# Two-block transformer kernel: full values in PSUM, low parts taken from there, double-buffered feed-forward inputs

**Trace summary.** The page is one execution under the profiler, slowest core; times in us unless marked ns, Lnnn a source line. Parts: engine busy times, 40 slices in busy tenths (PEclk is TensorE's granted clock), DMA queues, the critical chain, the costliest instruction groups (busy, mean ns, idle before and its releaser), DMA issues.

```text
span 546.3 us, 9012 instructions
## 1 busy us (share of the span) xinstructions
PE 496.1 (91%) x3004; PEld 332.2 (61%) x3004; DVE 388.5 (71%) x615; ACT 290.7 (53%) x509; POOL 168.5 (31%) x355
## 2 busy tenths in 40 slices
PE   3677899899998999989988898899999979999996
PEld 3354444334533454334333797798988968898986
DVE  3288688978789867888874639869777997637443
ACT  2312567667576755777675545235444744253452
POOL 4135476301003100757810254223051253031200
PEclk9988899899999999999999899999999999999999
DMA  8946025332133432442010600000000000101011
GB/s 294 253 109 136 20 41 143 91 64 57 41 78 77 78 78 52 91 93 41 1 58 23 212 1 1 1 2 0 0 0 1 1 1 2 40 0 38 0 40 38
DMA packets 17248, 31.38 MB, mean 57 GB/s; under 512 B 1856, under 2 KB 7744, under 8 KB 16448
## 3 DMA queue, kind: packets, MB, share of 16 engines
q1 hardware_dynamic: 17216, 30.97, 22.5%
HBM read 11.83 MB, written 2.10 MB: 25 GB/s over the span
## 4 chain that ended last, share of the span: by engine, by line
PE 70%; DVE 14%; ACT 7%; issue 4%; DMA 2%; POOL 1%; SPq 0%; DVEq 0%; ACTq 0%; POOLq 0%
PE bank L1252 49%; PE banks L1252 16%; DVE STK L1076 3%; ACT PT L885 2%; DVE MX L1069 2%; PE banks L370 2%; DVE XN L378 1%; DVE STAT L345 1%; PE bank L1325 1%; DVE XH L363 1%; DMA PT<-in_wmod 1%; ACT STK L954 1%; ACT AO L920 1%; DMA STK<-STK 1%; DVE XN L376 1%
## 5 line engine op out<-in xcount | busy, mean ns | idle before, releaser
L1252 PE MATMUL bank<-STK 128*128 128x256 f32 (+1 forms) x1024 | 203.1, 329 | 10.9 <-ACT PT L885 8.6
L1252 PEld LDWEIGHTS bank<-STK 128*128 128x128 f32 (+1 forms) x1024 | 140.5, 190 | 87.9 <-ACT PT L885 64.4
L1069 DVE TENSOR_REDUCE MX<-banks 128x2 f32<-128x1024 f32 x128 | 154.7, 1221 | 21.6 <-PE banks L1252 20.8
L885 ACT ACTIVATE PT<-bank 128x512 f32<-128x512 f32 x256 | 139.1, 597 | 55.2 <-PE bank L1252 53.5
L1076 DVE TENSOR_TENSOR STK<-PT,STK 128x512 fp32r<-128x512 f32 (+1 forms) x68 | 57.6, 851 | 63.0 <-ACT STK L954 62.8
L1252 PE MATMUL banks<-XN,STK 128*128 128x512 f32 x384 | 101.5, 403 | 0.7 <-ACT STK L954 0.4
L1252 PE MATMUL banks<-STK 64*128 64x512 f32 x256 | 96.8, 472 | 1.8 <-DMA STK<-STK 1.4
L947 ACT ACTIVATE PT<-banks,VEC_SB 128x512 f32<-128x512 f32 x64 | 44.1, 689 | 98.4 <-PE banks L1252 95.7
L1252 PEld LDWEIGHTS banks<-XN,STK 128*128 128x128 f32 x384 | 68.7, 190 | 17.1 <-ACT STK L954 3.9
L1252 PE MATMUL bank<-PT,AO 128*32 128x512 f32 x512 | 68.8, 610 | 0.0
L355 POOL TENSOR_SCALAR VE<-MV 128x4 f32<-128x4 f32 x16 | 7.5, 468 | 148.9 <-DVE MV L349 148.9
(11 more groups left out here) (123 smaller groups left out, 509.5 us busy)
## 6 DMA issues: line engine op xcount, KB each, us to landing
STK<-STK SPq DMA_DIRECT2D x64, 256.0 KB, 4.2
PT<-in_wmod SPq DMA_DIRECT2D x1, 2560.0 KB, 12.4
X<-in_x SPq DMA_DIRECT2D x4, 512.0 KB, 13.3
WRAW<-in_w SPq DMA_DIRECT2D x2, 1024.0 KB, 6.5
PT<-in_w SPq DMA_DIRECT2D x2, 1024.0 KB, 8.2
out_y<-X SPq DMA_DIRECT2D x8, 256.0 KB, 2.2
WRAW<-in_wqkv SPq DMA_DIRECT2D x1, 768.0 KB, 6.9
PT<-in_wmod SPq DMA_DIRECT2D x1, 512.0 KB, 5.7
```

Of the source, the lines that this page charges most:

```text
L885: a.activation(PTV[:, kt, j, :], bank[4 + j % 2], ACT.Exp, scale=SCALE).then_inc(exp_done, 1)
L1069: v.reduce_max(MX[:, (s // 4) % 2, :, (s // 2) % 2, 2 * (s % 2) + half], PS1[:, 2 * half:2 * half + 2, :], AX_X).then_inc(s1_free, 1)
L1252: return nc.tensor.matmul(out_, lhsT, rhs, start=start, stop=stop, skip_group_check=True)
```

**Starting point.**

| what | value |
|---|---|
| time, median of 3 runs | 547.69 us (547.53 to 548.01) |
| the profiled execution: time, span | 549.06 us, 546.3 us |
| busy over the span: TensorE, VectorE, ScalarE, GpSimd | 496.1, 388.5, 290.7, 168.5 us |
| 318.00 to 546.30 us: TensorE, VectorE, ScalarE busy, of 228.30 us | 216.39, 155.50, 104.29 us |
| granted clock in that stretch | 1.00 |

**Reference program.**

```python
# block 0: attention, then feed-forward
x = residual + (out @ wo + bo)
residual = x
xn = _modulate(_layernorm(x, ln2_w, ln2_b), shift_f, scale_f)
h = jax.nn.gelu(xn @ w1 + b1, approximate=False)
x = residual + (h @ w2 + b2)
# block 1: a state-space layer (s5), then feed-forward
y_mod = _ln(y) * (1 + scale_a[:, None]) + shift_a[:, None]
y = y + gate_a[:, None] * _s5(y_mod, ...)
y_norm = _ln(y) * (1 + scale_c[:, None]) + shift_c[:, None]
y_mod = y_norm * (1 + scale_ff[:, None]) + shift_ff[:, None]
h = jax.nn.gelu(y_mod @ W1 + b1)
return y + gate_ff[:, None] * (h @ W2 + b2)
```

**Patch.** ScalarE writes the high part first and then the full value back into the same PSUM bank, for the hidden values (HH), the feed-forward inputs (XN) and the s5 inputs (XN2). VectorE subtracts with the full value read from PSUM; the casts of the XN and XN2 inputs by VectorE go, as do HF and XNF2. XN has two buffers, used in turn by frame, and the next frame's inputs are made one step earlier on ScalarE in frames that carry s5, and inside the frame on VectorE. An up product waits for the low part of the step two before (`h_lo`), where it waited for the high part (`h_hi`). The second layer's weights are split in four chunks at four places of frames 3 and 4. All frames are written out, without loops.

```diff
-        XNF2 = sb("XNF2", [P, KT, S])
-        XN = sb("XN", [P, 2, KT, S], F32R)
+        XN = sb("XN", [P, 2, 2, KT, S], F32R)
...
-            frame(0, 0, False, True, True)
-            with engine.Fori(1, B - 1) as f:
-                frame(f, 0, True, True, True)
...
+            for f in range(FRAMES):
+                frame(f, f // B, 1 <= f <= B, f < FRAMES - 1, f < B)
...
+        LATER_W = {(B - 1, 5): (1, 0), (B - 1, 7): (2, 0), (B, 0): (1, 1), (B, 2): (2, 1)}
...
-            def xnf_out(f, layer):
+            def xn_out(f, layer):
 
                 ln, b = (1, 3)[layer], ffn_batch(f, layer)
                 for k in range(KT):
                     act.wait_ge(ffn["t_full"], 2 * f + (k + 1))
-                    act.wait_ge(xn_ready, 2 * f + (2 * B + k - 1))
-                    a.activation(XNF[:, k, :], bank[T_BANK + k], ACT.Identity, bias=ab(ln, 1, k, b),
-                                 scale=ab(ln, 0, k, b)).then_inc(ffn["xnf"], 1)
+                    t, bias, scale = bank[T_BANK + k], ab(ln, 1, k, b), ab(ln, 0, k, b)
+                    a.activation(XN[:, f % 2, 0, k, :], t, ACT.Identity, bias=bias, scale=scale)
+                    a.activation(t, t, ACT.Identity, bias=bias, scale=scale).then_inc(ffn["xnf"], 1)
...
                     act.wait_ge(n["up_full"], FT * f + (ft + 1))
-                    if positive(f) or ft >= 2:
-                        act.wait_ge(n["h_lo"], FT * f + (ft - 1))
                     func, b1 = ((ACT.Gelu, "b1_0"), (ACT.Gelu_apprx_tanh, "b1_1"))[layer]
-                    a.activation(HF[:, ft % 2, :], bank[UP_BANK + ft % 2], func, bias=vec(b1, ft))
...
-                    a.activation(HH[:, ft, :], bank[UP_BANK + ft % 2], func, bias=vec(b1, ft)).then_inc(n["h_hi"], 1)
+                    up = bank[UP_BANK + ft % 2]
+                    a.activation(HH[:, ft, :], up, func, bias=vec(b1, ft))
+                    a.activation(up, up, func, bias=vec(b1, ft)).then_inc(n["h_hi"], 1)
...
-                    if with_next and ft == (7 if with_s5 else 5):
-                        xnf_out(f + 1, 1 if new_layer else layer)
...
+                    if with_next and ft == (6 if with_s5 else 5):
+                        xn_out(f + 1, (f + 1) // B)
+                    if (f, ft) in LATER_W:
+                        which, c = LATER_W[f, ft]
...
-            def xn_split(f):
-
+            def xn_lo(f):
 
                 for k in range(KT):
                     dve.wait_ge(ffn["xnf"], 2 * f + (k + 1))
-                    xn_split_dve(dve, f + B, k, XNF, xn_part, xn_hi, xn_ready)
+                    lo_of(XN[:, f % 2, 1, k, :], bank[T_BANK + k], XN[:, f % 2, 0, k, :]).then_inc(xn_ready, 1)
...
                     if kind == "tail" and s == 3:
-                        xn_split(0)
+                        xn_lo(0)
...
-                        xn_split_dve(dve, j, k, XNF2, xn2_part, s5["xn_hi"], s5["xn_ready"])
+                        lo_of(XN2[:, k, 1, :], bank[T_BANK + k], XN2[:, k, 0, :]).then_inc(s5["xn_ready"], 1)
...
-                    lo_of(HL[:, ft, :], HF[:, ft % 2, :], HH[:, ft, :]).then_inc(ffn["h_lo"], 1)
+                    lo_of(HL[:, ft, :], bank[UP_BANK + ft % 2], HH[:, ft, :]).then_inc(ffn["h_lo"], 1)
...
-                if with_next:
-                    xn_split(f + 1)
-                new_layer = isinstance(f, int) and f == B - 1
-                if new_layer:
-                    w1_lo(1, RAW1, False)
+                    if with_next and ft == (7 if with_s5 else 6):
+                        xn_lo(f + 1)
+                    before = (f, ft - 1) if ft > 0 else (f - 1, FT - 1)
+                    if before in LATER_W:
+                        later_w_lo(*LATER_W[before])
                 residual(f, layer)
...
-                if new_layer:
-                    w2_lo(1, RAW2, False)
...
                 if positive(f) or ft >= 2:
-                    pe.wait_ge(ffn["h_hi"], FT * f + (ft - 1))
+                    pe.wait_ge(ffn["h_lo"], FT * f + (ft - 1))
                 parts(bank[UP_BANK + ft % 2], [(lambda p, k=k: W1P[:, p, k, ft * P:(ft + 1) * P],
-                                                lambda q, k=k: XN[:, q, k, :]) for k in range(KT)])\
+                                                lambda q, k=k: XN[:, f % 2, q, k, :]) for k in range(KT)])\
                     .then_inc(ffn["up_full"], 1)
```

More of the change, by code:

```diff
@@ L201, in cond_seq_kernel @@
         T1, T2, ROT, STATE = (PT[:, S * i:S * (i + 1)] for i in range(4))
-        HF = PT[:, 2048:3072].rearrange("p (s t) -> p s t", s=2)
         CYF = PT[:, 3072:4096].rearrange("p (m t) -> p m t", m=2)
@@ L381, in xn_part @@
         def xn_part(p, k):
-            return XN[:, p, k, :]
-        def xn2_part(p, k):
-            return XN2[:, k, p, :]
+            return XN[:, 0, p, k, :]
+        LATER_W = {(B - 1, 5): (1, 0), (B - 1, 7): (2, 0), (B, 0): (1, 1), (B, 2): (2, 1)}
         def alone(engine, semaphore, value):
@@ L921, in frame @@
                     if kind == "tail" and s == 3:
-                        xnf_out(0, 0)
+                        xn_out(0, 0)
             frame(0, "first")
@@ L957, in ffn_frame @@
                     if with_s5 and ft == 2:
+                        if j > 0:
+                            act.wait_ge(s5["out_full"], 2 * j)
                         for k in range(KT):
                             act.wait_ge(s5["t_full"], 2 * j + (k + 1))
-                            a.activation(XNF2[:, k, :], bank[T_BANK + k], ACT.Identity, bias=ab(2, 1, k, j),
-                                         scale=ab(2, 0, k, j)).then_inc(s5["xnf"], 1)
+                            t, bias, scale = bank[T_BANK + k], ab(2, 1, k, j), ab(2, 0, k, j)
+                            a.activation(XN2[:, k, 0, :], t, ACT.Identity, bias=bias, scale=scale)
+                            a.activation(t, t, ACT.Identity, bias=bias, scale=scale).then_inc(s5["xnf"], 1)
                     if with_s5 and ft == 3:
@@ L971, in ffn_frame @@
                             a.activation(CYP[:, m, 0, :], CYF[:, m, :], ACT.Copy).then_inc(s5["cy_hi"], 1)
-                    if with_next and ft == (7 if with_s5 else 5):
-                        xnf_out(f + 1, 1 if new_layer else layer)
-                if new_layer:
[L976 to L981, removed]
-                if new_layer:
[L983 to L987, removed]
+                    if with_next and ft == (6 if with_s5 else 5):
+                        xn_out(f + 1, (f + 1) // B)
+                    if (f, ft) in LATER_W:
+                        which, c = LATER_W[f, ft]
+                        act.wait_ge(s_raw1, 32)
+                        if which == 1:
+                            act.wait_ge(n["up_full"], FT * (B - 1) + WN * (c + 1))
+                            at = slice(c * WN * P, (c + 1) * WN * P)
+                            a.activation(W1P[:, 0, :, at], RAW1.rearrange("p (k n) -> p k n", k=KT)[:, :, at], ACT.Copy)\
+                                .then_inc(n["w1_hi"], 1)
+                        else:
+                            if c == 0:
+                                act.wait_ge(n["down_ft"], (FT - 1) * (B - 1) + WN)
+                            else:
+                                act.wait_ge(n["down_full"], 2 * B)
+                            at = slice(c * WN, (c + 1) * WN)
+                            a.activation(W2P[:, 0, at, :], RAW2.rearrange("p (f n) -> p f n", f=FT)[:, at, :], ACT.Copy)\
+                                .then_inc(n["w2_hi"], 1)
                 if isinstance(f, int) and f == 0:
@@ L1076, in lo_of, with w1_0 @@
                 return v.tensor_tensor(to, raw, hi.bitcast(F32), ALU.subtract)
-            def w1_lo(layer, raw, with_hi):
+            def w1_0(raw):
                 for c in range(W_CHUNKS):
                     at, k_n = slice(c * WN * P, (c + 1) * WN * P), raw.rearrange("p (k n) -> p k n", k=KT)
-                    if with_hi:
-                        copy_hi(W1P[:, 0, :, at], k_n[:, :, at]).then_inc(ffn["w1_hi"], 1)
-                    dve.wait_ge(ffn["w1_hi"], W_CHUNKS * layer + c + 1)
+                    copy_hi(W1P[:, 0, :, at], k_n[:, :, at]).then_inc(ffn["w1_hi"], 1)
+                    dve.wait_ge(ffn["w1_hi"], c + 1)
@@ L1085, in w1_lo, with w2_0 @@
                     lo_of(W1P[:, 1, :, at], k_n[:, :, at], W1P[:, 0, :, at]).then_inc(ffn["w1_lo"], 1)
-            def w2_lo(layer, raw, with_hi):
+            def w2_0(raw):
                 for c in range(W_CHUNKS):
                     at, f_n = slice(c * WN, (c + 1) * WN), raw.rearrange("p (f n) -> p f n", f=FT)
-                    if with_hi:
-                        copy_hi(W2P[:, 0, at, :], f_n[:, at, :]).then_inc(ffn["w2_hi"], 1)
-                    dve.wait_ge(ffn["w2_hi"], W_CHUNKS * layer + c + 1)
+                    copy_hi(W2P[:, 0, at, :], f_n[:, at, :]).then_inc(ffn["w2_hi"], 1)
+                    dve.wait_ge(ffn["w2_hi"], c + 1)
@@ L1094, in w2_lo, with later_w_lo @@
```

(22 more changed lines are left out.)

**Predicted.** The prediction took TensorE to bound the kernel from the first feed-forward frame on. Its terms, 4.8 + 1.2 - 3.3 = 2.7 us slower, led from 547.7 to 550.4 us, range 546.8 to 552.8.

**Effect.** The kernel now needs 2.2% more time.

The changed kernel took 559.38 us (median of 4 runs, 557.86 to 560.47) where the kernel before took 547.61 us in the same comparison: a ratio of 1.0217 (95% interval 1.0187 to 1.0246), 11.8 us slower. The profiled execution took 557.86 us, with a span of 556.1 us. Every kernel here spreads over a few us from run to run, and longer runs go with a lower mean granted clock, so differences of 1 to 2 us between medians are not firm.

The account below looks back on a forecast made before the run.

Parts of the forecast that it names:

- Inside a frame there is slack: Up products within a frame: waiting for the subtraction before overwriting a PSUM bank costs nothing there, only at frame starts.
- The first inputs: about 1.2 us: End of attention: ScalarE makes the first inputs twice, 1.44 us more between exponentials, about 1.2 us on the path.
- The third up product's wait: about 4.8 us: Frame starts: the third up product waits one subtraction more, 0.69 us, or 1.62 beside GpSimd; sum about 4.8 us.
- its strongest way of being faster: PSUM subtraction stays near 0.7 us beside GpSimd, 6.4 us of holes go, seven starts cost 0.6 each: 545.7 us; faster 0.20.
- The gain: about 3.3 us: Feed-forward frames: double buffer and moved splits win part of five long TensorE holes, 6.4 us in all; about 3.3 us.
- Written-out frames count as nothing: All feed-forward frames: unrolling them, without loops, was counted as no change in time.

**Why the prediction was wrong.**

**The main cause.** The kernel became 11.8 us slower (559.4 against 547.6 us), mostly because ScalarE makes the next frame's inputs one step earlier in frames 1 to 4, the four that also carry the s5 layer, ahead of the frame's last Gelu. The inputs are now four copies instead of two, 2.65 us in frame 1 (356.80 to 359.45 us). The last Gelu waits behind them, so does the low part that VectorE takes from it, and TensorE's last down product stood idle for 1.49, 1.49, 2.13 and 2.14 us in frames 1 to 4. With only these copies put back behind the last Gelu the kernel took 552.2 us, 7.2 us less, and TensorE's waits of this kind fell by 6.0 us.

**Inside a frame there is slack.** This step failed. The prediction looked for new waits at the starts of frames and took the rest of a frame as free, because the up product's changed wait has slack there. For the up products that held: only the third of each frame waits. But its sum had no term for ScalarE's order of work. It treated the earlier inputs as a relief for VectorE, and did not see that their copies stand between two Gelus, which cost the 7.2 us. The second buffer makes that order possible; the early start buys nothing, since the next frame begins only after about 5.5 us of s5 products. With the copies after the Gelu no hole appeared at the next frame's start.

**The first inputs: about 1.2 us.** The prediction charged 1.2 us for ScalarE's two extra copies of the first frame's inputs at the end of attention. That wait was sized well: TensorE waited 2.42 us where it had waited 1.09. The rest was missed. The granted clock fell to 0.50 from about 292 to 299 us, the first up product took 2.93 us instead of 1.65, and the stretch up to frame 1 lost 4.18 us. With the first inputs alone made in the old way, the kernel took 557.5 us (1.9 less). With the next frame's inputs behind the last Gelu in both, the old way gave 548.5 and the new 552.2 us (3.7 less), but on two chips; their ratios to the kernel before, each on its own chip, are 0.9979 and 1.0052. So the first inputs cost some 2 to 4 us. What share the low clock has in it is not shown. It also came in the traces with the first inputs made in the old way, after a wait of 1.08 us: it fell between 290 and 293 us in all six traces of the changed kernel and its variants, and at that place in neither trace of the kernel before, with loops or without. Run counts do not settle it: a mean clock over 0.981 came in 1 of 18 runs of kernels with the wait of 2.42 us, in 10 of 24 of the changed kernel's variants with the wait of 1.08 us, and in 28 of 38 of the kernel before, but 7 of those 10 belong to one kernel on the second chip. What sets the clock in a given run stays open.

**The third up product's wait: about 4.8 us.** The prediction charged this for the up product that now waits until VectorE has read the PSUM bank. The waits are there, 0.69 to 1.09 us at eight products, 6.0 us in all. As a net cost the term was wrong. Frames 5 and 6 grew by 0.46 us each, less than the 0.70 and 0.69 us of waiting in them. And the same edit pays it back: the subtraction with one operand in PSUM never took over 0.693 us in the changed kernel, where from SBUF it was stretched to 2.859 us beside GpSimd. With the other two parts undone, the trace with the full value in PSUM had frame 1 at 33.6 us and the one with it in SBUF at 35.5, while frames 2, 3, 5, 6 and 7 were 0.4 to 0.7 us longer with it in PSUM; the times were 548.5 us in PSUM and 550.4 us in SBUF, and no loss can be measured. The prediction had used a stretched subtraction (1.62 us) to price the new wait, and kept the short one for its strongest way of being faster. That premise held, and the time still went the other way. The sum given for that way, 545.7 us, also left out the 1.2 us that the prediction itself charged for the first inputs.

The Trainium skill, page GPSIMD Engine Reference, section 1. Specifications, says that GpSimd's SBUF interfaces are shared with VectorE, with contention for VectorE instructions that have two SBUF inputs. The traces agree: 2.859 us at most with two SBUF inputs, 0.693 with one input in PSUM.

**The gain: about 3.3 us.** The prediction expected this from five holes of the kernel before, 6.4 us, all of which it took to end on VectorE or ScalarE. The row of the 0.77 us names `issue` instead, a time in which the engine waited for nothing that the profile shows. The mechanism was partly right. Frame 1 became 1.18 us shorter: its old holes of 1.10 and 1.47 us went, and 0.77 us came at its start, beside the 1.49 us at its end. At the change of layers 0.77 and 2.27 us became 0.69 and 0.97. But the hole of 0.78 us in frame 4 became 1.58 us, behind a VectorE multiplication that took 2.71 us there (0.69 elsewhere) while GpSimd worked. And a weight chunk split in frame 3 ahead of the last low part left a hole of 1.24 us even with the inputs in their old place. With the copies put back behind the last Gelu, frames 1 and 4 took 33.7 and 36.9 us, together 3.8 us less than in the kernel before, a gain of the forecast size; frame 3, with that weight chunk and the wait at its start, lost 2.2 us.

**Written-out frames count as nothing.** The prediction put nothing down for taking the loops away, and this held: the kernel before with its frames written out took 546.6 us beside 548.1 (ratio 0.9934 to 1.0004).

**What to carry to other kernels.**

When work moves to an earlier step, write down each engine's new order and ask what now stands behind it: a second buffer removes the reason to wait, but work done early delays what the critical engine needs next, as the last Gelu stood ready here behind 2.65 us of copies. Moving a cast from VectorE to a second ScalarE copy is no gain where ScalarE feeds TensorE, as it does between exponentials (a wait of 2.42 us for 1.09). A new wait should be priced together with what the same edit shortens.

**What the runs showed of the hardware.**

A VectorE subtraction of 128x512 in float32 took 0.66 to 0.69 us with one input in PSUM, also beside GpSimd (0.69 us at 442.83 us, within a GpSimd addition of 2.39 us from 441.51). With both inputs in SBUF it had the same median (0.692 us), but up to 2.86 us beside GpSimd. ScalarE's second Gelu into the same PSUM bank took 660 ns on average, beside 692 ns for the first into SBUF (float32r); in the kernel before, the Gelu in float32 into SBUF took 689 ns. In the trace of the old first inputs the granted clock halved near 291 us (to 1.2 of 2.4 GHz) after a wait of only 1.08 us, and runs of one and the same kernel differ in it: of the kernel before, runs with a mean clock of 0.973 to 0.976 had spans of 548.2 to 550.3 us, runs with 0.982 to 0.991 had 543.8 to 547.0 us.
